# Weight product of the first graph convolution moved ahead of its aggregation, and the border between two convolutions made elementwise

## What was changed

`stage_gcn_dense` and `stage_mix0_fold` are gone. The first convolution's product with `L0_gnn_W1` is taken in the prologue, one block beside each of the first 49 one-hot batches, from the normalised rows, before they are scaled by `dinv` and stored. What is left between the convolutions is one stage, `stage_border`: VectorE computes `acc * dinv + b`, ScalarE `relu(. * dinv)`, with the mixer's two folding products and their copies (now on ScalarE) in the same stage.

```diff
-def stage_mix0_fold(nc, k, wq, wout_t):
-def stage_gcn_dense(nc, k, name, acc, w, bias, table):
...
 def stage_prologue(...)
+                sp.dma_start(w_sb[:, :, :], w.rearrange("(c p) n -> p c n", p=P)).then_inc(w_there, 16)
...
-                dve.wait_ge(normed, NB)
+                dve.wait_ge(projected, NB)
                 for b in range(DVE_GROUPS * CG):
-                    nc.vector.tensor_scalar(acc[:, b, 0:D], xn[:, b, :], k.dinv[:, b:b + 1], None, ALU.mult).then_inc(scaled, 1)
+                    nc.vector.tensor_scalar(acc[:, b, 0:D], acc[:, b, 0:D], k.dinv[:, b:b + 1], None, ALU.mult).then_inc(scaled, 1)
...
+                def turn_rows(b):
+                    pe.wait_ge(normed, b + 1)
+                    if b >= 2:
+                        pe.wait_ge(projected, b - 1)
+                    for c in range(2):
+                        last = nc.tensor.transpose(psC[:, b % 2, c * P:(c + 1) * P], xn[:, b, c * P:(c + 1) * P], k.ident[:, :])
+                    last.then_inc(xt_turned, 1)
+                def project(b):
+                    pe.wait_ge(xt_copied, b + 1)
+                    for c in range(2):
+                        last = nc.tensor.matmul(psC[:, b % 2, D:2 * D], xt[:, b % 2, c * P:(c + 1) * P], w_sb[:, c, :], start=(c == 0), stop=(c == 1))
+                    last.then_inc(made, 1)
...
+                pe.wait_ge(w_there, 16)
                 for n in range(BATCHES):
+                    if n < NB:
+                        turn_rows(n)
                     pe.wait_ge(hot_ready, n + 1)
...
                     last.then_inc(histed, 1)
+                    if n < NB:
+                        project(n)
...
             def _(act):
-                for g in range(SG):
-                    for b in range(g * CG, (g + 1) * CG):
-                        nc.scalar.activation(xn[:, b, :], acc[:, b, 0:D], ACT.Identity, scale=..., bias=...).then_inc(normed, 1)
-                    move(g)
-                    if g:
-                        move_turned(g - 1)
+                AHEAD = 6
+                for b in range(AHEAD):
+                    normalise(b)
+                for n in range(BATCHES):
+                    if n < NB:
+                        act.wait_ge(xt_turned, n + 1)
+                        nc.scalar.activation(xt[:, n % 2, :], psC[:, n % 2, 0:D], ACT.Copy).then_inc(xt_copied, 1)
+                    if n + AHEAD < NB:
+                        normalise(n + AHEAD)
+                    if n % per == 0 and n:
+                        move(n // per - 1)
+                    if n % per == 7 and n > per and n // per - 1 < TAIL_GROUP:
+                        move_turned(n // per - 1)
+                    if n < NB:
+                        act.wait_ge(made, n + 1)
+                        act.wait_ge(normed, n + 1)
+                        nc.scalar.activation(acc[:, n, 0:D], psC[:, n % 2, D:2 * D], ACT.Copy).then_inc(projected, 1)
...
+def stage_border(nc, k, acc, bias, table, wq, wout_t):
+            def _(sp):
+                sp.dma_start(b_sb[:, :], on_all(bias)).then_inc(b_there, 16)
+                sp.dma_start(wo_sb[:, :, :], wout_t.rearrange("(g p) c -> p g c", p=P)).then_inc(w_there, 16)
+                sp.dma_start(wq_sb[:, :, :], wq.rearrange("(g p) c -> p g c", p=P)).then_inc(w_there, 16)
+                for g in range(NG):
+                    sp.wait_ge(scaled, (g + 1) * CG)
+                    sp.dma_start(in_blocks(table)[:, g * CG:(g + 1) * CG, :], acc[:, g * CG:(g + 1) * CG, 0:D]).then_inc(stored, 16)
+            def _(dve):
+                dve.wait_ge(b_there, 16)
+                for b in range(NB):
+                    nc.vector.scalar_tensor_tensor(out=acc[:, b, 0:D], in0=acc[:, b, 0:D], scalar=k.dinv[:, b:b + 1], in1=b_sb[:, :],
+                                                   op0=ALU.mult, op1=ALU.add).then_inc(biased, 1)
+            def _(act):
+                for b in range(NB):
+                    act.wait_ge(biased, b + 1)
+                    nc.scalar.activation(acc[:, b, 0:D], acc[:, b, 0:D], ACT.Relu, scale=k.dinv[:, b:b + 1]).then_inc(scaled, 1)
+                    if b == 3 * CG:
+                        act.wait_ge(made, 4)
+                        nc.scalar.activation(a1[:, :, :], pa[:, :, :], ACT.Copy).then_inc(copied, 1)
+                    if b == 5 * CG:
+                        act.wait_ge(folded, 1)
+                        nc.scalar.activation(k.mix[:, :, :], pm[:, :, :], ACT.Copy).then_inc(kept, 1)
+            def _(pe):
...
-                stage_mix0_fold(nc, k, a["L0_mix_Wqkv"][0:INNER0, :], a["L0_mix_Wout_t"])
-                stage_gcn_dense(nc, k, "dense0", acc, a["L0_gnn_W1"], a["L0_gnn_b1"], table=table[1])
+                stage_border(nc, k, acc, a["L0_gnn_b1"], table[1], a["L0_mix_Wqkv"][0:INNER0, :], a["L0_mix_Wout_t"])
```

More of the change, by code:

```diff
@@ L800, with stage_prologue @@
 EDGE_ROW = 3 * P + 1
-def stage_prologue(nc, k, edges, tile_last, tile_src, steps_dst, x, acc, xn, table, to_clear):
+def stage_prologue(nc, k, edges, tile_last, tile_src, steps_dst, x, w, acc, xn, table, to_clear):
     with ExitStack() as ctx:
@@ L837, in stage_prologue @@
         mean, var, dev, rstd, t, lower = (sb(n, [P, NB]) for n in ("mean", "var", "dev", "rstd", "t", "lower"))
+        w_sb = sb("w", [P, 2, D])
+        xt = sb("xt", [P, 2, D])
         diag = got_srcf
@@ L848, in stage_prologue @@
                                                                                             "totalled", "inverted", "dinv_root"))
+        w_there, xt_turned, xt_copied, made, projected = (sem(n) for n in ("w_there", "xt_turned", "xt_copied", "made", "projected"))
         dinv_done, scaled, scaled_act, stored, dst_kept = (sem(n) for n in ("dinv_done", "scaled", "scaled_act", "stored", "dst_kept"))
@@ L1002, in _ @@
                 dve.wait_ge(weighed, 2)
-                w = k.weight[:, :]
-                then(nc.vector.tensor_copy(parts[:, :, 1], w))
+                then(nc.vector.tensor_copy(parts[:, :, 1], k.weight[:, :]))
                 settle()
-                then(nc.vector.tensor_tensor(rest[:, :], w, parts[:, :, 1], ALU.subtract))
+                then(nc.vector.tensor_tensor(rest[:, :], k.weight[:, :], parts[:, :, 1], ALU.subtract))
                 settle()
@@ L1133, in move_turned, with normalise @@
                     nc.scalar.activation(turned_sums[:, g % 2, :, :].rearrange("p q d -> p (q d)"), psA[:, g % 2, 0:2 * P], ACT.Copy).then_inc(sums_moved, 1)
+                def normalise(b):
+                    nc.scalar.activation(xn[:, b, :], acc[:, b, 0:D], ACT.Identity, scale=rstd[:, b:b + 1], bias=lower[:, b:b + 1]).then_inc(normed, 1)
+                AHEAD = 6
+                per = P // BATCH
                 act.wait_ge(normable, 1)
-                for g in range(SG):
-                    for b in range(g * CG, (g + 1) * CG):
-                        nc.scalar.activation(xn[:, b, :], acc[:, b, 0:D], ACT.Identity, scale=rstd[:, b:b + 1], bias=lower[:, b:b + 1]).then_inc(normed, 1)
-                    move(g)
-                    if g:
-                        move_turned(g - 1)
-                move_turned(SG - 1)
+                for b in range(AHEAD):
[14 more added lines that the diff above has]
+                        nc.scalar.activation(acc[:, n, 0:D], psC[:, n % 2, D:2 * D], ACT.Copy).then_inc(projected, 1)
+                move(SG - 1)
+                for g in range(TAIL_GROUP, SG):
+                    move_turned(g)
                 act.wait_ge(inverted, 1)
@@ L1145, in _ @@
                 act.wait_ge(dinv_done, 1)
-                act.wait_ge(normed, NB)
+                act.wait_ge(projected, NB)
                 for b in range(DVE_GROUPS * CG, NB):
-                    nc.scalar.activation(acc[:, b, 0:D], xn[:, b, :], ACT.Copy, scale=k.dinv[:, b:b + 1]).then_inc(scaled_act, 1)
+                    nc.scalar.activation(acc[:, b, 0:D], acc[:, b, 0:D], ACT.Copy, scale=k.dinv[:, b:b + 1]).then_inc(scaled_act, 1)
+def stage_border(nc, k, acc, bias, table, wq, wout_t):
+    with ExitStack() as ctx:
+        sb, ps, sem = allocators(nc, ctx, "border")
+        b_sb = sb("b", [P, D])
+        wq_sb = sb("wq", [P, 4, D])
+        wo_sb = sb("wo", [P, 4, D])
+        a1 = sb("a1", [P, 4, D])
+        pa = ps("pa", [P, 4, D])
+        pm = ps("pm", [P, 2, D])
+        b_there, w_there, biased, scaled, stored = (sem(n) for n in ("b_there", "w_there", "biased", "scaled", "stored"))
+        made, copied, folded, kept = (sem(n) for n in ("made", "copied", "folded", "kept"))
+        with nc.Block() as block:
+            @block.sync
+            def _(sp):
[5 more added lines that the diff above has]
+                    sp.dma_start(in_blocks(table)[:, g * CG:(g + 1) * CG, :], acc[:, g * CG:(g + 1) * CG, 0:D]).then_inc(stored, 16)
+                sp.wait_ge(stored, 16 * NG)
+            @block.vector
+            def _(dve):
[3 more added lines that the diff above has]
```

(16 more changed lines are left out.)

## The computation

```python
def gcn_conv(x, src, dst, ew, W, b, n):          # n = 6250 nodes, 100000 edges, D = 256
    x = x @ W
    ...                                           # self loops of weight 1 appended: src_l, dst_l, ew_l
    deg = segment_sum(ew_l, dst_l)
    dinv = where(deg > 0, rsqrt(deg), 0)
    norm = dinv[src_l] * ew_l * dinv[dst_l]
    return segment_sum(norm[:, None] * x[src_l], dst_l) + b

h = relu(gcn_conv(x, src, dst, edge_weight, W1, b1, n))     # x: the layer-normed rows
out = gcn_conv(h, src, dst, edge_weight, W2, b2, n)

# mixer, 8 heads of 64: dots = k^T v summed over the nodes; out = q @ dots / n @ Wout^T + bout
```

## The kernel as it stood

| what | value |
|---|---|
| time, median of 3 runs | 6631.54 us (6629.08 to 6635.96) |
| profiled execution, own time | 6630.43 us |
| its span | 6628.7 us, 83384 instructions |
| PE / VectorE / ScalarE / GpSimd busy | 67% / 59% / 34% / 55% of the span |
| granted TensorE clock, mean | 0.783 of full speed |
| first gather of the first aggregation | 231.64 us |
| last VectorE work of the first aggregation's stage | 1254.07 us, 1.87 us long |
| first gather of the second aggregation | 1357.10 us |

### One profiled run, no edit

How to read it: one execution, slowest core, us unless ns; L and a number is a source line. 1 busy time by engine, 2 the same in 40 slices (tenths; PEclk the granted TensorE clock), 3 DMA queues, 4 the chain that set the end, 5 groups by cost and what they waited for, 6 DMA issues and landing times. The chain is left out here.

```text
span 6628.7 us, 83384 instructions
## 1 busy us (share of the span) xinstructions
PE 4454.5 (67%) x16290; PEld 2992.8 (45%) x16291; DVE 3929.2 (59%) x13256; ACT 2274.1 (34%) x7945; POOL 3618.4 (55%) x3644
## 2 busy tenths in 40 slices
PE   2477777655555676995467777774466666595699
PEld 2354555444444465663234444443344444342466
DVE  9655566455555564334477777776677888762010
ACT  1233333100000022221177777774344455341122
POOL 0477777367777722121667777735777777402211
PEclk5688888877778797997777777776677777797899
DMA  4333333233333332334644444424444444411321
GB/s 176 109 110 111 109 111 110 75 101 103 103 104 103 104 102 74 76 79 107 185 120 115 117 114 117 115 65 83 129 126 129 129 129 130 130 56 41 101 37 19
DMA packets 405092, 688.98 MB, mean 104 GB/s; under 512 B 88152, under 2 KB 285124, under 8 KB 403249
## 3 DMA queue, kind: packets, MB, share of 16 engines
q0 software_dynamic: 183536, 466.73, 26.7%
q1 hardware_dynamic: 207136, 212.10, 10.3%
q10 hardware_dynamic: 14112, 6.90, 0.5%
HBM read 557.40 MB, written 116.41 MB: 102 GB/s over the span
## 5 line engine op out<-in xcount | busy, mean ns | idle before, releaser
L2200 POOL DMA_INDIRECT gat_rows<-table,src_idx x1664 | 1651.9, 993 | 603.2 <-issue 443.0
L157 POOL DMA_INDIRECT conv_rows<-table,tile_src x1568 | 1504.7, 960 | 816.2 <-issue 467.5
L2263 PE MATMUL gat_bank<-gat_rows,gat_hot 128*128 128x264 f32 (+1 forms) x3328 | 1312.6, 533 | 551.9 <-DVE acc L2132 376.3
L191 PE MATMUL conv_part<-conv_rows,conv_hot 128*128 x3328 | 1093.5, 497 | 696.0 <-POOLq L150 610.3
L191 PEld LDWEIGHTS conv_part<-conv_rows,conv_hot 128*128 128x128 f32 x3328 | 822.3, 256 | 976.0 <-issue 818.5
L228 DVE TENSOR_TENSOR acc<-acc,conv_part 128x256 f32 x1664 | 701.5, 422 | 848.3 <-PE conv_part L191 724.3
L2307 ACT ACTIVATE gat_rows<-gat_rows 128x64 f32<-128x64 f32 (+1 forms) x4160 | 1164.1, 365 | 0.1
L2263 PEld LDWEIGHTS gat_bank<-gat_rows,gat_hot 128*128 128x128 f32 x3328 | 754.1, 254 | 894.0 <-DVE acc L2132 575.0
L2132 DVE TENSOR_TENSOR acc<-acc,gat_bank 128x264 f32 (+1 forms) x1664 | 703.1, 423 | 372.3 <-PE gat_bank L2263 215.1
L215 DVE TENSOR_SCALAR conv_hot<-iota,lane,weight 128x128 f32<-128x128 f32 x1664 | 448.1, 358 | 5.7 <-PEq L91 5.7
L1413 ACT ACTIVATE mid_xt<-mid_pt 128x512 f32<-128x512 f32 x49 | 29.1, 596 | 1090.7 <-PE mid_pt L1250 1090.7
(11 more groups left out here) (552 smaller groups left out, 5896.3 us busy)
## 6 DMA issues: line engine op xcount, KB each, us to landing
gat_rows<-table,src_idx POOLq DMA_INDIRECT x1664
conv_rows<-table,tile_src POOLq DMA_INDIRECT x1568, 2.8
experts_w<-in_L_ffn_w SPq DMA_DIRECT2D x16, 1024.0 KB, 11.0
table<-acc SPq DMA_DIRECT2D x14, 896.0 KB
gat_rec<-record SPq DMA_DIRECT2D x52, 160.2 KB
experts_x<-slots SPq DMA_DIRECT2D x8, 1032.0 KB, 6.2
slots<-prep_zeros SPq DMA_DIRECT2D x8, 1024.0 KB
experts_wd<-in_L_ffn_Wd POOLq DMA_DIRECT2D x8, 1024.0 KB
```

The lines of the kernel that those rows point to most:

```text
L157: nc.gpsimd.indirect_dma_start(out=rows[:, t % RINGT, :], out_offset=None, in_=table, in_offset=bass.IndirectOffsetOnAxis(ap=k.tile_src[:, ...
L191: nc.tensor.matmul(part[j % BANKS][:, 0:D], hot[:, h, j, :], rows[:, bass.ds(slots[j], 1), :].rearrange("p a d -> p (a d)"), start=True, s ...
L2200: nc.gpsimd.indirect_dma_start(out=rows[:, s % SLOTS, :], out_offset=None, in_=table, in_offset=bass.IndirectOffsetOnAxis(ap=k.src_idx[:, ...
L2263: nc.tensor.matmul(bank[s % BANKS][:, 0:ROW], hot[:, s // G % 2, s % G, :], rows[:, s % SLOTS, :], start=True, stop=True).then_inc(multipl ...
```

## Forecast, written ahead of the run

The prediction took ScalarE's passes, closely followed by stores, to bound the border, and VectorE's 2.60 us batches mostly to bound the prologue. Sum: 6631.5 - 68 + 5 = 6569 us, range 6556 to 6590.

## On the chip

The edit saved 0.97% of the run time.

| | before | after |
|---|---|---|
| median time | 6630.31 us (6625.49 to 6635.96, 4 runs) | 6564.23 us (6559.48 to 6568.68, 4 runs) |
| ratio | | 0.9903, 95% interval 0.9891 to 0.9916 |
| profiled execution, own time | 6630.43 us | 6559.48 us |
| its span | 6628.7 us | 6557.5 us |
| first gather of the first aggregation | 231.64 us | 233.56 us |

The medians differ by 66.1 us (their plain quotient is 0.9900, inside the interval). The two stretches that the change touches account for 101.16 - 33.41 - (233.56 - 231.64) = 65.8 us of it. The profiled execution after is the quickest of its four, and its span is 71.2 us shorter: the 5.4 us that are left fall in code that both kernels share, 5.0 us of it behind the second aggregation's first gather, and the runs of one kernel scatter by more than that.

The account below looks back on a forecast made before the run.

Parts of the forecast that it names:

- 68 us saved between the convolutions: Between the convolutions, the stretch to the next gather falls from 101.2 to 33 us: 5 start, 22 ScalarE, 6 store and barriers.
- VectorE keeps ahead of ScalarE: In the new border, VectorE's 49 passes stay ahead of ScalarE's 49 ReLU passes, which take 20 us.
- Storing bounds it nearly as tightly: In the new border, stores of 6.4 MB limit the time nearly as tightly as ScalarE's passes do.
- 5 us lost in the prologue: Prologue batches on TensorE mostly fit under VectorE's 2.60 us, but lapses to the low clock (3.15 us) cost 5 us.
- A TensorE that is always busy should be granted 2.4 GHz: In the prologue, constant work should mostly bring the high clock, fitting batches under 2.60 us; low clock throughout costs 27 us.
- The strongest way to slower: Prologue steps run as one unoverlapped chain, about 4.4 us a batch, 88 us lost, 6652 us; slower given 0.02.

## Review

### Why the time fell by 66 us, and where the prediction was right or wrong

The forecast was 6569 us (6556 to 6590), 68 us gained between the convolutions and 5 lost in the prologue; measured were 6564.23 us. The trace has 67.75 us gained between the convolutions and the prologue's first gather 1.9 us later.

**The main cause of the outcome** is that the stage between the two convolutions, which nothing else ran beside, no longer carries each block through TensorE. The time from the last work of the first aggregation to the first gather of the second fell from 101.16 to 33.41 us. Of the 67.75 us, 50.2 are the 49 blocks themselves (71.8 us through scale, transpose, copy, product, bias and ReLU; 21.6 us as one VectorE and one ScalarE pass each). 16.8 us are the fold stage and the weight loads with their barriers, which stood one behind the other (17.62 + 5.43 us) and shrank to 6.3 us of barrier and bias load, the fold now lying beside the passes; with the fold put back as its own stage alone, the stretch was 14.9 us longer and the kernel took 6576.64 us. The last 0.7 us lie between the last pass and the gather. Before, the stretch began at 1255.94 us and its parts began and ended with these rows:

```profile
1258.11 0.50 SPq L547 DMA_DIRECT2D fold_wo<-in_L_mix_Wout_t  x1
...
1273.56 0.37 SPq L709 DMA_DIRECT2D dense_out_w<-in_L_gnn_W  x1
...
1278.99 1.14 DVE L735 TENSOR_SCALAR dense_staged<-acc,dinv 128x256 f32<-128x256 f32 x4 [6.10 <-PEq L635]
...
1350.43 0.35 DVE L741 TENSOR_SCALAR acc<-acc,dinv 128x256 f32<-128x256 f32 x1
```

**"68 us saved between the convolutions": right.** The forecast took 5 us until VectorE starts, 22 for ScalarE's passes and 6 for the last store and the barriers. Measured: 6.3 (1.7 of barrier, then 4.5 from the bias load's issue; the forecast's 5 was short by about that barrier), 21.6 and 5.6. The weights of the old fold had come 5.2 us after their issue at 1258.11. ScalarE's pass cost 0.40 us, as the same kind of pass did in the prologue before.

**"VectorE keeps ahead of ScalarE": true, but with nothing to spare.** Its 49 passes took 19.49 us, 0.398 each, against ScalarE's 0.404. The plain scaling passes of the prologue took 7.44 us for 28, 0.266 each. The Trainium skill (VectorE: DVE Perf Modes, "Mode 2×_2P — use both read ports for one tensor") states that an fp32 operation with one tensor source in SBUF can use both read ports for twice the rate, while one with a second tensor operand stays at the single rate. The trace goes that way, 0.266 against 0.398 us, by a factor of 1.5 and not of 2.

**"Storing bounds it nearly as tightly": the traces bear it out.** When the fold was taken out of the border, ScalarE was through 1.4 us sooner and the gather followed after the same 5.6 us, so the stores still kept up. But they had next to no room left: the DMA engines were then busy 0.90 or more of every 2 us, at 309 to 359 GB/s. The table's 6.4 MB take 18 to 19 us at 330 to 350 GB/s (an estimate from the mean rate there, 330, and from that of the prologue's stores, up to 354), against 19.6 us of passes. By that estimate still faster passes would gain a microsecond or two here and then wait for the stores; no run tried it.

**"5 us lost in the prologue": this was the mis-sized term.** The first gather came 1.9 us later, and the product's own part is 1.0 us: the degree-counting loop took 143.39 us with it and 142.35 us with it left out. A second execution of the same prologue, in the kernel with the fold put back, took 144.06 us, which makes it 1.7. The forecast had reckoned a batch on TensorE at 3.15 us at the low clock against VectorE's 2.60 and charged each slow batch the difference. Slow batches did occur, 2.97 us each, in some 44% of the loop by its mean clock of 0.78. But VectorE's one-hot matrices have two buffers, so TensorE may fall behind without stopping it. In each slow spell TensorE fell behind, and at the high clock, where it worked a batch off in 1.88 us, it caught up. VectorE waited for TensorE's one-hot products 1.5 us in the loop, against 0.7 before, and all of it ahead of 70.5 us: the loop starts with both buffers full, so there was no slack yet. In the second execution the clock stayed at 0.50 until about 76 us, and there VectorE did pay for each slow batch, 0.28 us three times after a first wait of 1.21. What was charged per batch should have been charged only while the lag has used up the buffers.

**"A TensorE that is always busy should be granted 2.4 GHz": partly.** In the changed kernel the clock went up and down: 0.99 from 72.3 to 86.3 us, 0.50 from 86.3 to 99.5, 0.99 again, on average 0.78 from 66 to 200 us. TensorE was not always busy there, 110.69 of these 134 us, and it could be nearly so and still have the low clock (12.93 of the 13.2 us to 99.5). With the product made twice it was busy 95% of the time and had 1.00 from 80 to 200 us. The term came out small not because the clock was high, but because the lag fitted into the slack. By the forecast's own price, 27 us for a loop wholly at the low clock, 44% of it would have cost 12 us. That its 5 us came within a few microseconds was in part luck: too little time at the low clock and too high a charge for it worked against each other.

**The strongest way to slower, a chain without overlap, 88 us lost: did not happen.** At the low clock a batch took 2.97 us and not 4.4, with TensorE busy 98% of it, so the copies ran beside its products. At the high clock a whole round on TensorE took 1.88 us, well under VectorE's 2.60. With the product made twice it took 2.74 us, and only then did the work begin to cost, 6.2 us for the second product.

**Was it the product or the elementwise passes that made the old stage long?** Both, and neither alone would have paid much. With half of the product left out of it, the 49 blocks took 62.2 us; with one of VectorE's three passes left out, 62.5 us, TensorE now busy 99.9% of the time from 1290 to 1340 us. At the high clock a block took 1.42 us with all its work and 1.20 us with either part gone. Each edit alone brings 9 to 10 of the 72 us, since the other engine takes over. The new border is at 21.6 us because both went: without a product there is no scaling ahead of it and no PSUM result to fetch, and what is left was split over two engines. That those two together give all 50 us is the sum of the trace, not a run that moved the product and kept three passes; that one was not tried.

### What to carry to other kernels

A product that commutes with an aggregation can be made on either side of it. Put it in the stage where TensorE waits for another engine, and compare that engine's period with TensorE's whole round: while the round is shorter the product is nearly free (1.0 to 1.7 us here for work that took TensorE about 62 us in the old place), and beyond it every block pays the difference. A spell in which it is longer costs nothing as long as the buffers between the two hold the lag. When a stage is held by two engines at nearly the same pace, judge an edit by what the other engine allows; and short stages that end in a barrier cost their load latency each time, so merge them beside one that has idle engines.

### What the runs showed of the hardware that was not expected

TensorE's clock stayed at 1.2 GHz (0.50) from 86.3 to 99.5 us although TensorE was busy 12.93 of these 13.20 us; it had fallen there after 14 us at 0.99 in which TensorE was busy 78% of the time, with a wait of 0.86 us in each of the last three batches:

```profile
83.68 0.56 PE L1053 MATMUL prep_psH<-prep_parts,prep_hot 128*128 128x4 bf16 x16 [0.86 <-DVE prep_hot L923]
...
86.73 2.05 PE L1022 MATMUL prep_psC<-prep_w,prep_xt 128*128 128x256 f32 x4
88.57 0.63 PE L1016 MATMUL prep_psC<-ident,xn 128*128 128x128 f32 x2
```

The Trainium skill (TensorE: Matmul & The Clock Gate, "What's actually happening") says that activity releases the throttle. The trace agrees in the end, at 99.5 us, but only after 13 us of nearly unbroken work here, and after 6 us at the start of the loop (10 us in the kernel with the fold put back, TensorE busy 1.93 or more of every 2 us).

In these runs the loop with more work had the higher clock. With the product made twice the granted clock was 1.00 through 120 us of the loop, with TensorE 95% busy; with it made once, 0.78 at 83% busy (110.69 of 134 us), and 0.77 at 84% in the kernel with the fold put back. The doubled product was profiled in one execution only, so how regularly it gets this clock is open.

The fold's last eight products took 3.72 us in the kernel before and 5.70 us in the same stage put ahead of the new border, and 5.60 us in the kernel without the bias pass: the same instructions, depending on when the clock rose (1.00 throughout in the first, 0.50 for the first half of them in the other two).
